# A new order of steps for four attention blocks: context work in smaller pieces, norms on one engine, key stacks in two parts

## The chip, the cores and the metric

The kernel runs on one Trainium2 chip, on all 8 cores; each core does one sequence of the batch of 8 and nothing is exchanged. The metric is the device time of the slowest core in microseconds (us). A matmul runs on TensorE (PE), reductions and norms on VectorE (DVE), exponentials and copies out of PSUM on ScalarE (ACT), some elementwise work on GpSimd (POOL); SyncE (SP) starts the DMA transfers.

## The reference, cut to what matters

The token rows `x` (256 x 128 per core) pass through four blocks with the context `ctx` (1601 x 128 per core) and one condition row `cond`:

```
x = L0(x): layer norm, one-head attention over ctx, router over 3 experts, gate
x = L1(x): x + gate * self_attention(mod(ln(x))); x + cross_attention(ln(x), ln(ctx)); x + gate * mlp(mod(ln(x)))   # tanh gelu
x = L2(x): x + self_attention(ln(x)); x + cross_attention(ln(x), ctx, mask); x + mlp(ln(x))                         # erf gelu
x = L3(x): x + cross_attention(ada_ln(x), ada_ln(ctx))
attention(q, k, v): 16 heads of width 8, softmax(q k^T / sqrt(8)) v over 256 or 1601 keys
```

The two self attentions and three cross attentions are "units" 0 to 4: units 0 and 2 are self attentions (256 keys), units 1, 3 and 4 cross attentions (1601 keys). One MLP follows unit 1 and one follows unit 3.

## The kernel before, in words

Each core keeps all 256 rows in two halves of 128. A unit's heads are 8 pairs in two batches of 4 pairs, so each unit has 4 batches of maxima: (half 0, batch 0), (0, 1), (1, 0), (1, 1).

- Norm: `norm` on DVE (L1506) makes mean and variance, a bit-trick guess of the inverse root and three Newton steps; for the (block, half) pairs in `ON_POOL` the Newton steps and the last scaling run on POOL (L883, L884, `end_norm` L723). `turn_x` (L950) transposes the normed half, ACT writes it to `xT` (L1329).
- Queries: `query` (L1144) gives a 128x128 product, ACT and DVE split it into three bf16 parts (L1407, L1705 to L1707), `stack_parts` (L905) places them on 64 rows per head by 0/1 matmuls, and ACT copies the stack out (L1425). Two of the 64 rows carry the negated row maximum, and the keys have ones there. In self units the keys go the same way (`self_keys`, `self_stack`, L1434), where ACT adds those ones as a bias.
- Maxima: for each head and chunk of 401 keys `maximum` (L1181) makes scores in one of three PSUM banks (the ring) and DVE reduces them (L1679). 32 of them make a batch of a cross unit. Then `negated` (L1600 to L1602) and `neg` (L1197, ACT L1442) write the negated maxima into the query stack.
- Turns: `scores` (L1208) makes 8 tiles of transposed scores in one of two wide PSUM buffers (`st`), ACT takes the exponential of 128x1024 in one instruction (L1449), `values` (L1229) multiplies with values and ones. A cross half has 26 turns, 13 a batch; `take` (L1455) copies the sums out. The turns of a batch need its maxima.
- Behind the last turn of a half comes its chain: `spread` (L1241, DVE L1712), `o_turn` (L1248), `project` (L1255), residual and norm (L1723 on), after units 1 and 3 an MLP (`hidden` L1262, ACT gelu L1464, `mlp_out` L905) and another norm, and the next unit's query and stack. The exponential and the gelu need different ScalarE tables; the load (ACT_TABLE_LOAD) stands right before the first use.
- Context work: `ctx_turn` (L923) transposes the normed context, `ctx_keys` (L932, ACT L1301 into `kf` and `k_parts`) and `ctx_values` (L940, ACT L1309) project it, both in pieces of 1024 columns through `st`. POOL splits the keys in parts (`ctx_split`, L869 to L871), SP stores them to an image in DRAM (L769) and loads the stack of the next cross unit (L792).

Every engine goes through one list, `STEPS`, in its order; each takes the steps that concern it. `plan()` makes the list: a model of the engines with the durations in `COST` emits at each point the step that could start first, with ranks (chains first, then `neg`, `values`, and maxima or scores according to `NEEDED_AHEAD`, the lead in turns that the maxima should keep over the exponentials). Context steps are `extras`: each has a due time (unit, half, turn), and goes in earlier where the model sees a gap for it. The table only sets the order.

Of the kernel before, what the change touches and what calls it, by code (L numbers as in the profile page):

```python
# [30 lines left out]
I32 = mybir.dt.int32  # L31
# [18 lines left out]
TURNS_OF_CTX = -(-CT * 128 // TURN)  # L50
# [18 lines left out]
def pieces(u, n):  # L69
# [20 lines left out]
ON_POOL = ((3, 0), (4, 0), (6, 0), (6, 1), (7, 0), (7, 1))  # L90
# [7 lines left out]
NORM_ON_DVE, NORM_ON_POOL = (("DVE", 3.3),), (("DVE", 1.5), ("POOL", 2.9))  # L98
COST = {
    "turn": (0.2, ("ACT", 0.47)), "query": (0.25, ("ACT", 0.7), ("DVE", 0.85)), "self_keys": (0.25, ("ACT", 0.7), ("DVE", 0.85)),  # L100
    "self_values": (0.25, ("ACT", 0.3)), "self_stack": (1.5, ("ACT", 1.4)), "stack": (0.75, ("ACT", 0.6)),
    "max": (0.13, ("DVE", 0.52)), "self_max": (0.16, ("DVE", 0.66)), "negated": (None, ("DVE", 0.62)),
    "neg": (0.07, ("ACT", 1.2)), "scores": (0.36, ("ACT", 1.03)), "values": (0.57,), "take": (None, ("ACT", 0.4)),
    "spread": (0.6, ("DVE", 0.6)), "o_turn": (0.2, ("ACT", 0.3)), "project": (0.25,), "mlp_out": (1.0,),
    "hidden": (1.0, ("ACT", 1.17)), "ctx_values": (1.6, ("ACT", 0.85)), "ctx_turn": (0.6, ("ACT", 1.1)),
    "ctx_keys": (1.75, ("ACT", 2.15)), "ctx_split": (None, ("POOL", 3.0)), "ctx_ratio": (None, ("POOL", 11.0)),
    "gates": (0.5, ("DVE", 1.0)), "biases": (1.0, ("DVE", 0.9)), "add_bias": (None, ("POOL", 5.0)),
}
DRAIN, HOP, LOAD = 0.2, 0.06, 17.0
AT_ONCE = 0.08  # L110
NEEDED_AHEAD = 2
# [11 lines left out]
def plan():  # L123
# [46 lines left out]
    add(("proto_norm",))  # L170
    busy = {"PE": 0.0, "DVE": 5.5, "ACT": 0.0, "POOL": 8.0}
# [11 lines left out]
    def needs(step):  # L183
# [7 lines left out]
        if name == "self_stack":  # L191
            return [("self_keys", *step[1:])]
        if name == "stack":
            return [("query", u, step[2])]
        if name in ("max", "self_max"):
            keys_ = ([("self_stack", u, h) for h in range(HALVES)] if u in SELF_UNITS else [("k_loaded", u)])
            return keys_ + [("stack", u, step[2], step[3] * BP // GP)]
# [110 lines left out]
    extras += [(("ctx_values", 4, c), ("take", 2, *last), (3, 1, 10 + 5 * c)) for c in range(TURNS_OF_CTX)]  # L308

    def extra(until=None, gap=None):  # L310

        while extras:
# [13 lines left out]
    while len(summed) < len(turns) or any(chains):  # L326
# [170 lines left out]
def build(nc, A, out):  # L497
    with ExitStack() as ctx:
# [119 lines left out]
        to_stack = bits[:, D:].rearrange("p (k a m n) -> p k a m n", k=2, a=PAIRS, m=3)  # L618
# [269 lines left out]
        def _(pe):  # L888
# [27 lines left out]
            def ctx_turn(step):  # L916
# [9 lines left out]
            def project_ctx(step, c, weight, src):  # L926

                buf = free_turn(step)
                end = min((c + 1) * TURN, NC)
                for a in range(c * TURN, end, 512):  # L930
                    b = min(a + 512, end)
                    ins = pe.matmul(buf[:, a - c * TURN:b - c * TURN], weight, src[:, a:b], start=True, stop=True)  # L932
                ins.then_inc(st_full, 1)

            def project_ctx_rows(step, c, weight, src):

                buf = free_turn(step)
                for t in range(8 * c, min(8 * c + 8, CT)):
                    r, at = rows_in(t), (t - 8 * c) * D
# [218 lines left out]
            def stack_parts(step, kind, made_by, pairs):  # L1158
# [107 lines left out]
            def mlp_out(step):  # L1266
# [16 lines left out]
                        "self_stack": lambda step: stack_parts(step, 1, ("self_keys", *step[1:]), range(PAIRS)),  # L1283
# [7 lines left out]
        def _(act):  # L1291
# [168 lines left out]
            def hidden(step):  # L1460
                _, m, s = step
                buf = turn_is_full(act, step)
                for n in range(FF // D):
# [12 lines left out]
                        "scores": scores, "take": take, "o_turn": o_turn, "hidden": hidden}  # L1476
# [5 lines left out]
        def _(dve):  # L1482
# [12 lines left out]
            def inverse_root_guess(y, var, eps, v, minus_half, a):  # L1495
# [7 lines left out]
                link(dve.tensor_scalar(a.bitcast(I32), v.bitcast(I32), 1, None, ALU.logical_shift_right))  # L1503
                return dve.tensor_scalar(y.bitcast(I32), a.bitcast(I32), -1.0, float(0x5f3759df), ALU.mult, ALU.add)  # L1504
# [237 lines left out]
def constants():  # L1742
# [16 lines left out]
    to_stack = b[:, D:].reshape(128, 2, PAIRS, 3, D)  # L1759
# [63 lines left out]
```

## Time and profile before

| | |
|---|---|
| median of 3 runs | 517.0 us (513.01 to 517.08) |
| the profiled execution | 515.73 us, span of its slowest core 513.9 us |
| spans of the 8 cores | 507.4 to 513.9 us |
| PE busy | 424.0 us, 83% of the span |
| DVE busy | 306.3 us, 60% |
| ACT busy | 289.1 us, 56% |
| POOL busy | 91.2 us, 18% |

The profiled execution is one run; its time holds 1.8 us around the span. A stage table (busy time of each engine between two moments) and the timeline are what tells which engine sets the pace of a stage; busy shares of the whole span mix stages with different limits. Moments are us from the span's start on core 3.

### The profile page before, as it was taken

The numbers are of one execution on the slowest core, as the hardware profiler recorded it, in microseconds if no ns is written. First come the engines' busy times: TensorE is split into PE (matmuls) and PEld (weight loads), VectorE is DVE, ScalarE is ACT, GpSimd is POOL, SyncE is SP. The second block draws the span as 40 slices with busy tenths as digits, with TensorE's granted clock in tenths as the row PEclk, the third lists the DMA queues.
The fourth block names the chain that finished last, engine by engine and source line by source line (L and its number), as shares of the span: only waits on it lengthen the run. The fifth ranks groups of instructions, "written<-read, shape, count | busy, mean of one in ns | idle before, by whom it ended". The sixth has DMA issues, their size and how long they took to land.

```text
span 513.9 us, 13672 instructions; the slowest of 8 cores (507.4 to 513.9 us)
## 1 busy us (share of the span) xinstructions
PE 424.0 (83%) x5522; PEld 264.7 (51%) x5522; DVE 306.3 (60%) x802; ACT 289.1 (56%) x406; POOL 91.2 (18%) x135
## 2 busy tenths in 40 slices
PE   1779959687899889877657789998897989889986
PEld 1468746366145446555643542544564646546643
DVE  2571366625979586620248479867853694679910
ACT  2311345564048676876536621767676737758785
POOL 2920524870000072200000000003422002200000
PEclk9988779578659897989767955989997986979989
DMA  7983000466000056400000000002470000000000
GB/s 216 309 272 87 0 1 2 96 158 197 0 1 3 1 134 167 153 3 1 1 0 2 2 1 0 3 3 66 129 254 5 4 1 1 3 1 3 8 3 8
DMA packets 9152, 29.56 MB, mean 58 GB/s; under 512 B 1010, under 2 KB 2035, under 8 KB 8580
## 3 DMA queue, kind: packets, MB, share of 16 engines
q1 hardware_dynamic: 9092, 28.69, 19.6%
q8 instruction: 47, 0.77, 0.6%
q14 instruction: 13, 0.11, 0.1%
HBM read 21.12 MB, written 9.20 MB: 59 GB/s over the span
## 4 chain that ended last, share of the span: by engine, by line
PE 59%; DVE 17%; ACT 15%; issue 7%; DMA 1%; SPq 1%; ACTq 0%
PE banks L1229 16%; DVE chunk_max L1679 10%; PE banks L1181 9%; PE st L1208 8%; ACT probs L1449 6%; PE st L905 4%; PE st L940 3%; ACT q_stack L1442 2%; PE banks L1241 2%; PE st L932 2%; PE st L1063 2%; PE banks L1047 1%; PE banks L1144 1%; PE banks L905 1%; DMA columns<-in_columns 1%
## 5 line engine op out<-in xcount | busy, mean ns | idle before, releaser
L1679 DVE TENSOR_REDUCE chunk_max<-banks 128x1 f32<-128x401 f32 (+1 forms) x384 | 195.3, 566 | 53.3 <-PE banks L1181 50.3
L1449 ACT ACTIVATE probs<-st 128x1024 f32<-128x1024 f32 x172 | 172.7, 1023 | 48.3 <-PE st L1208 45.3
L1229 PE MATMUL banks<-probs,v_ones 128*16 128x128 f32 (+1 forms) x2752 | 119.0, 296 | 11.8 <-ACT probs L1449 10.1
L1181 PE MATMUL banks<-k_stack,q_stack 64*128 64x401 bf16 (+1 forms) x384 | 116.5, 379 | 14.1 <-DVE chunk_max L1679 9.0
L1229 PEld LDWEIGHTS banks<-probs,v_ones 128*16 128x16 f32 (+1 forms) x2752 | 63.9, 101 | 45.2 <-ACT probs L1449 26.6
L1208 PE MATMUL st<-q_stack,k_stack 64*128 64x128 bf16 (+1 forms) x1248 | 72.8, 232 | 4.7 <-ACT q_stack L1442 3.0
L1181 PEld LDWEIGHTS banks<-k_stack,q_stack 64*128 64x128 bf16 x384 | 30.7, 97 | 74.6 <-issue 71.4
L1208 PEld LDWEIGHTS st<-q_stack,k_stack 64*128 64x128 bf16 (+1 forms) x1248 | 49.9, 101 | 23.6 <-issue 15.7
L869 POOL TENSOR_TENSOR kf<-kf,k_parts 128x401 f32<-128x401 f32 (+1 forms) x12 | 11.4, 948 | 210.0 <-ACT k_parts L1301 210.0
L1442 ACT ACTIVATE q_stack<-banks 8x512 bf16<-8x512 bf16 x40 | 23.6, 589 | 44.0 <-PE banks L1197 43.4
L1712 DVE RECIPROCAL den_inv<-banks 128x16 f32<-128x16 f32 x10 | 2.6, 257 | 47.9 <-PE banks L1241 47.9
L905 PE MATMUL st<-parts,const_bits 128*128 128x128 bf16 x336 | 26.0, 244 | 5.5 <-DVE parts L1707 3.7
L1685 DVE TENSOR_REDUCE chunk_max<-banks 128x2 f32<-128x512 f32 x32 | 20.6, 684 | 12.4 <-PE banks L1191 12.3
L905 PEld LDWEIGHTS st<-parts,const_bits 128*128 128x128 bf16 x336 | 23.7, 112 | 8.2 <-DVE parts L1707 5.3
L883 POOL TENSOR_SCALAR root<-rstd,root 128x1 f32<-128x1 f32 x18 | 6.1, 341 | 80.5 <-DVE rstd L1504 79.3
L1191 PE MATMUL banks<-self_stack,q_stack 64*128 64x256 bf16 x64 | 12.2, 334 | 5.5 <-DVE chunk_max L1685 3.0
L1723 DVE TENSOR_TENSOR x<-x,banks 128x128 f32<-128x128 f32 x12 | 3.4, 286 | 22.3 <-PE banks L905 12.4
L940 PE MATMUL st<-main_weights,ctxT 128*128 128x128 f32 (+1 forms) x78 | 15.5, 380 | 0.0
L835 POOL TENSOR_SCALAR k_parts<-ctx_rows,ctx_mv,ctx_rstd 128x128 f32<-128x128 f32 (+1 forms) x13 | 10.3, 811 | 29.0 <-DVE ctx_rstd L1541 29.0
L940 PEld LDWEIGHTS st<-main_weights,ctxT 128*128 128x128 f32 (+1 forms) x78 | 14.5, 283 | 1.2 <-ACT probs L1449 0.4
L1241 PE MATMUL banks<-const,o_sums 128*128 128x36 f32 x80 | 11.1, 286 | 4.3 <-ACT o_sums L1455 3.9
L1705 DVE TENSOR_TENSOR whole<-whole,parts 128x128 f32<-128x128 f32 x14 | 4.1, 289 | 16.8 <-ACT parts L1408 16.8
(211 smaller groups left out, 461.4 us busy)
## 6 DMA issues: line engine op xcount, KB each, us to landing
k_stack<-stack_image SPq DMA_DIRECT2D x6, 1601.0 KB, 11.6
stack_image<-k_parts SPq DMA_DIRECT2D x18, 400.2 KB, 5.8
main_weights<-in_weights_main SPq DMA_DIRECT2D x1, 2304.0 KB, 23.2
stack_image<-in_fixed_rows SPq DMA_DIRECT2D x8, 200.1 KB
const_bits<-in_const_bits SPq DMA_DIRECT2D x1, 1568.0 KB, 27.2
k_stack<-in_weights_proto SPq DMA_DIRECT2D x1, 1408.0 KB, 11.9
k_stack<-in_weights_sequence SPq DMA_DIRECT2D x1, 1284.5 KB, 16.0
ctx_rows<-in_ctx_rows SPq DMA_DIRECT2D x1, 832.0 KB, 8.3
```

The source lines that it names most:

```text
L869: link(pool.tensor_tensor(kf[:, at], kf[:, at], k_parts[:, 0, at], ALU.subtract))
L905: ins = pe.matmul(dst, lhs, rhs, start=(n == 0), stop=(n == len(pairs) - 1), skip_group_check=True)
L940: ins = pe.matmul(buf[0:r, at:at + D], src[:, 128 * t:128 * t + r], weight, start=True, stop=True, skip_group_check=True)
L1181: pe.matmul(free_bank(step)[:, 0:n], q_stack[head, pair, half(s)], stack(u)[head, pair, c * MXW:c * MXW + n], start=True, stop=True).then_ ...
L1191: ins = pe.matmul(buf[:, k * T:(k + 1) * T], q_stack[head, pair, half(s)], stack(u)[head, pair, 0:T], start=True, stop=True, skip_group_ch ...
L1208: ins = pe.matmul(buf[0:r, at:at + QH], stack(u)[head, BP * b + i, t * 128:t * 128 + r], q_stack[head, BP * b + i, half(s)], start=True, s ...
L1229: ins = pe.matmul(ob[32 * k:32 * k + VW, (at % 2) * T + par * QH:(at % 2) * T + (par + 1) * QH], vx[VALUES_OF[u]][0:r, t, head, :], probs[ ...
L1241: ins = pe.matmul(heads[:, b, par], o_sums[:, b, half(par)], pick[:, par], start=True, stop=True, skip_group_check=True)
L1442: ins = act.activation(q_stack[at, BP * b:BP * (b + 1), half(s)], buf[at, 0:QH].unsqueeze(1).to_broadcast([MAXROWS, BP, QH]), ACT.Copy)
L1449: act.activation(p, buf, ACT.Exp, scale=SCALE8).then_inc(st_read, 1)
L1679: dve.tensor_reduce(chunk_max[:, i, par, c:c + 1], buf[:, 0:min(MXW, NC - c * MXW)], AX.X, ALU.max).then_inc(ring_read["dve"], 1)
L1685: dve.tensor_reduce(chunk_max[:, 2 * i:2 * i + 2, par, 0], buf.rearrange("p (k n) -> p k n", k=2), AX.X, ALU.max).then_inc(ring_read["dve" ...
```

## The change

- `COST`, `DRAIN`, `NEEDED_AHEAD` (2 to 4) and the rules for extras are new: `plan()` gives another order. An extra goes into a gap only if ACT is free for it too, and gaps behind maxima are measured by DVE. The due times of the context steps move.
- Context work goes in pieces of `CTXW` = 512 columns: 4 steps in place of 2, the last of 65 columns.
- `ON_POOL` is empty: all norms are finished on DVE.
- `self_stack` is a step for each group of 4 pairs; the ones of the maximum rows come from one more matmul of one row per pair, not from ACT's bias, and ACT copies each group with one instruction.
- `gelu_set` after the last turn of unit 1 loads the gelu table early, `exp_set` after the last gelu of the first MLP loads the exponential's.
- The guess of the inverse root takes one instruction less.

```diff
-TURNS_OF_CTX = -(-CT * 128 // TURN)
+CTXW = 512
+TURNS_OF_CTX = -(-CT * 128 // CTXW)
...
-ON_POOL = ((3, 0), (4, 0), (6, 0), (6, 1), (7, 0), (7, 1))
+ON_POOL = ()
...
-    "max": (0.13, ("DVE", 0.52)), "self_max": (0.16, ("DVE", 0.66)), "negated": (None, ("DVE", 0.62)),
+    "max": (0.15, ("DVE", 0.51)), "self_max": (0.21, ("DVE", 0.66)), "negated": (None, ("DVE", 0.66)),
...
+COST_OF_PART = {"ctx_values": 3 * ((1.03, ("ACT", 0.6)),) + ((0.3, ("ACT", 0.27)),),
+                "ctx_turn": 3 * ((0.56, ("ACT", 0.6)),) + ((0.15, ("ACT", 0.27)),),
+                "ctx_keys": 3 * ((0.87, ("ACT", 1.2)),) + ((0.15, ("ACT", 0.5)),)}
...
-NEEDED_AHEAD = 2
+NEEDED_AHEAD = 4
+GAP_OVER, ACT_OVER = 0.0, 0.5
...
+        if step == ("hidden", 0, HALVES - 1):
+            add(step)
+            return emit(("exp_set",))
...
-    extras += [(("ctx_ratio",), ("take", 1, 0, 0), (1, 0, 8))]
-    extras += [(("ctx_keys", 3, c), ("take", 1, 0, 0), (1, 0, 12 + 5 * c)) for c in range(TURNS_OF_CTX)]
-    extras += [(("ctx_split", 3, c), None, (1, 0, 18)) for c in range(CHUNKS)]
+    extras += [(("ctx_keys", 3, c), None, (1, 0, 8 + 4 * c)) for c in range(TURNS_OF_CTX)]
+    extras += [(("ctx_split", 3, c), None, (1, 0, 20)) for c in range(CHUNKS)]
+    extras += [(("ctx_ratio",), ("take", 1, 0, 0), (1, 0, 20))]
     extras += [(("ctx_values", 3, c), ("take", 1, *last), (3, 0, 0)) for c in range(TURNS_OF_CTX)]
-    extras += [(("ctx_turn", "L3", c), None, (3, 0, 5 + 5 * c)) for c in range(TURNS_OF_CTX)]
-    extras += [(("ctx_keys", 4, c), ("take", 2, *last), (3, 0, 15 + 5 * c)) for c in range(TURNS_OF_CTX)]
+    extras += [(("ctx_turn", "L3", c), None, (3, 0, 4 + c)) for c in range(TURNS_OF_CTX)]
+    extras += [(("ctx_keys", 4, c), None, (3, 0, 8 + 4 * c)) for c in range(TURNS_OF_CTX)]
...
             if until is not None and due <= until or cost is None or gap is not None and start_of(step) is not None and (
-                    start_of(step) - busy["PE"] + cost <= gap):
+                    start_of(step) - busy["PE"] + cost <= gap and busy["ACT"] + act <= act_free):
...
+            if (u, s, n) == (1, HALVES - 1, TURNS[u] - 1):
+                emit(("gelu_set",))
...
                 buf = free_turn(step)
-                end = min((c + 1) * TURN, NC)
-                for a in range(c * TURN, end, 512):
-                    b = min(a + 512, end)
-                    ins = pe.matmul(buf[:, a - c * TURN:b - c * TURN], weight, src[:, a:b], start=True, stop=True)
-                ins.then_inc(st_full, 1)
+                a, b = c * CTXW, min((c + 1) * CTXW, NC)
+                pe.matmul(buf[:, 0:b - a], weight, src[:, a:b], start=True, stop=True).then_inc(st_full, 1)
...
-                    ins = accumulate(buf[:, n * QH:(n + 1) * QH],
-                                     [(to_stack[:, kind, pair, part, :], parts[:, kind, step[2], part, :]) for part in range(3)])
+                    products = [(to_stack[:, kind, pair, part, :], parts[:, kind, step[2], part, :]) for part in range(3)]
+                    if kind:
+                        products += [(max_rows[:, n, :], ones_row)]
+                    ins = accumulate(buf[:, n * QH:(n + 1) * QH], products)
...
-                s = step[2]
-                buf = turn_is_full(act, step).rearrange("p (g j n) -> p j g n", g=GROUPS, j=GP)
-                dst = self_stack[:, :, half(s)].rearrange("p (g j) n -> p j g n", j=GP)
-                for j in range(GP):
-
-                    ins = act.activation(dst[:, j], buf[:, j], ACT.Identity, bias=const[:, CONST_MAX + j:CONST_MAX + j + 1])
-                ins.then_inc(st_read, 1)
+                _, u, s, g = step
+                buf = turn_is_full(act, step)[:, 0:GP * QH].rearrange("p (a n) -> p a n", n=QH)
+                act.activation(self_stack[:, GP * g:GP * (g + 1), half(s)], buf, ACT.Copy).then_inc(st_read, 1)
...
-                link(dve.tensor_scalar(a.bitcast(I32), v.bitcast(I32), 1, None, ALU.logical_shift_right))
-                return dve.tensor_scalar(y.bitcast(I32), a.bitcast(I32), -1.0, float(0x5f3759df), ALU.mult, ALU.add)
+
+                return dve.tensor_scalar(y.bitcast(I32), v.bitcast(I32), -0.5, float(0x5f3759df), ALU.mult, ALU.add)
```

What this moves shows at three places. The first is on PE, at the start of unit 1's maxima (L1181): L940 is `ctx_values` of unit 1, L950 to L905 the second half's turn, query and stack. Before:

```order
L940 MATMUL st<-main_weights,ctxT1 128x128 x4
L940 MATMUL st<-main_weights,ctxT1 65x128
L905 MATMUL st<-parts,const_bits 128x128 x24
L950 MATMUL banks<-const,xn 128x128
L1144 MATMUL banks<-xT,main_weights 128x128
L905 MATMUL st<-parts,const_bits 128x128 x24
L1181 MATMUL banks<-k_stack,q_stack 128x401 x6
L1181 MATMUL banks<-k_stack,q_stack 128x398 x2
L1181 MATMUL banks<-k_stack,q_stack 128x401 x6
L1181 MATMUL banks<-k_stack,q_stack 128x398 x2
```

Now (line numbers are the changed kernel's; L955 is `ctx_keys` of unit 3, L962 `ctx_values`, L930 the stack, L1205 a maximum):

```order
L972 MATMUL banks<-const,xn 128x128
L1166 MATMUL banks<-xT,main_weights 128x128
L955 MATMUL st<-ctxT0,main_weights 128x512
L930 MATMUL st<-parts,const_bits 128x128 x24
L1205 MATMUL banks<-k_stack,q_stack 128x401 x3
L955 MATMUL st<-ctxT0,main_weights 128x512
L1205 MATMUL banks<-k_stack,q_stack 128x401 x2
L955 MATMUL st<-ctxT0,main_weights 128x512
L1205 MATMUL banks<-k_stack,q_stack 128x401
L1205 MATMUL banks<-k_stack,q_stack 128x398 x2
L955 MATMUL st<-ctxT0,main_weights 128x65
L1205 MATMUL banks<-k_stack,q_stack 128x401 x6
```

The keys of unit 3, 1601 columns, stood before between turns of unit 1's first half, in two pieces; now they stand in the first batch, one piece ahead of the last query stack and three between maxima.

The second is on PE where unit 3's maxima end and unit 4's begin: L1197 is the last `neg` of unit 3, L1208 and L1229 are turns, L950 and L1144 unit 4's turn and query, L940 `ctx_values` of unit 4. Before:

```order
L950 MATMUL banks<-const,xn 128x128
L1208 MATMUL st<-q_stack,k_stack 128x128 x16
L1144 MATMUL banks<-xT,main_weights 128x128
L1229 MATMUL banks<-probs,v_ones1 16x128 x8
L940 MATMUL st<-main_weights,ctxT1 128x128 x4
L940 MATMUL st<-main_weights,ctxT1 65x128
L1208 MATMUL st<-q_stack,k_stack 128x128 x8
L1229 MATMUL banks<-probs,v_ones1 16x128 x8
L905 MATMUL st<-parts,const_bits 128x128 x24
L1229 MATMUL banks<-probs,v_ones1 16x128 x8
L1181 MATMUL banks<-k_stack,q_stack 128x401 x3
```

Now (L930 is the second part of unit 4's query stack, L1221 the last `neg` of unit 3, L1232 and L1253 are turns, L1205 is a maximum, of unit 3 up to the first row of 128x398 behind L1253, of unit 4 after it):

```order
L930 MATMUL st<-parts,const_bits 128x128 x12
L1253 MATMUL banks<-probs,v_ones1 16x128 x8
L1205 MATMUL banks<-k_stack,q_stack 128x398
L1205 MATMUL banks<-k_stack,q_stack 128x401 x2
L1232 MATMUL st<-q_stack,k_stack 65x128 x8
L1205 MATMUL banks<-k_stack,q_stack 128x401
L1221 MATMUL banks<-const_bits,neg_cols 128x128
L1253 MATMUL banks<-probs,v_ones1 16x128 x8
L1205 MATMUL banks<-k_stack,q_stack 128x401 x3
L1205 MATMUL banks<-k_stack,q_stack 128x398
L1232 MATMUL st<-q_stack,k_stack 128x128 x8
```

The query stack of unit 4 is now made before unit 3's last maxima are through, its values stand at the start of unit 3, and unit 4's maxima follow those of unit 3 at once.

The third is on ACT, in the chain of the second half behind unit 1 (L1309 and L1311 take out the values of unit 3, L1301 the context of unit 4, L1329 the turned rows, L1464 the gelu). Before:

```order
L1458 ACTIVATE o_norm<-banks 128x128
L1309 ACTIVATE v_ones1<-st 128x128x8
L1309 ACTIVATE v_ones1<-st 128x64x8
L1311 ACTIVATE v_ones1<-st 65x16x8
L1301 ACTIVATE ctxT1<-st,seq_cols 128x1024
L1329 ACTIVATE xT<-banks,seq_cols 128x128
L1301 ACTIVATE ctxT1<-st,seq_cols 128x577
L1464 ACT_TABLE_LOAD
L1464 ACTIVATE hT<-st,columns 128x128 x4
```

Now (L1474 and L1477 are the two early loads, L1335 and L1337 the values, L1355 the turned rows, L1492 the gelu, L1326 the context):

```order
L1474 ACT_TABLE_LOAD
L1474 ACTIVATE set_wanted<-columns 128x1
L1486 ACTIVATE o_norm<-banks 128x128
L1335 ACTIVATE v_ones1<-st 128x64x8 x3
L1355 ACTIVATE xT<-banks,seq_cols 128x128
L1337 ACTIVATE v_ones1<-st 65x16x8
L1492 ACTIVATE hT<-st,columns 128x128 x4
L1477 ACT_TABLE_LOAD
L1477 ACTIVATE set_wanted<-columns 128x1
L1326 ACTIVATE ctxT1<-st,seq_cols 128x512 x3
L1326 ACTIVATE ctxT1<-st,seq_cols 128x65
L1355 ACTIVATE xT<-banks,columns 128x128
L1433 ACTIVATE whole<-banks,columns 128x128
```

Both table loads leave the places right before the gelu and the exponential, and the context for unit 4 goes behind the gelu.

## Rows read from the trace of the kernel before

**Rows 1.** Spans and granted TensorE clock of the cores and dies.
```profile
core 3: 513.9 us, clock 0.838
...
die 0 (median of its cores): 510.4 us, clock 0.840
```

**Rows 2.** Busy time by stage, core 3: us, engines (instructions), clock, DMA, GB/s.
```profile
128.40:144.50 16.10, 14.44 (x35) 3.14 (x32) 15.93 (x35) 0.39 (x1) 0.00 (x0) 0.63 0.00 0
144.50:164.30 19.80, 18.73 (x314) 10.87 (x313) 16.77 (x36) 13.36 (x14) 0.00 (x0) 0.78 0.01 2
164.30:189.70 25.40, 22.37 (x357) 11.39 (x353) 17.61 (x36) 17.67 (x20) 9.31 (x12) 0.93 0.23 50
189.70:221.00 31.30, 28.05 (x450) 18.33 (x445) 21.17 (x55) 22.50 (x34) 6.13 (x16) 0.89 0.51 146
...
241.20:297.60 56.40, 39.37 (x394) 29.04 (x394) 28.19 (x103) 29.11 (x52) 0.00 (x0) 0.75 0.00 1
297.60:317.50 19.90, 18.35 (x60) 6.18 (x59) 16.89 (x38) 2.68 (x6) 0.00 (x0) 0.50 0.00 1
317.50:336.30 18.80, 17.75 (x314) 10.55 (x313) 16.79 (x36) 13.36 (x14) 0.00 (x0) 0.83 0.01 3
336.30:361.90 25.60, 22.80 (x352) 11.97 (x346) 17.43 (x37) 17.82 (x20) 6.05 (x8) 0.93 0.17 50
361.90:390.50 28.60, 24.55 (x427) 16.15 (x427) 19.69 (x49) 20.74 (x26) 8.81 (x20) 1.00 0.50 159
390.50:402.10 11.60, 9.41 (x126) 6.78 (x119) 1.66 (x6) 7.34 (x13) 0.58 (x2) 0.71 0.01 2
402.10:420.10 18.00, 16.46 (x281) 9.59 (x276) 16.83 (x37) 10.79 (x12) 0.00 (x0) 0.98 0.01 3
...
471.40:490.20 18.80, 18.27 (x368) 11.85 (x366) 17.11 (x36) 15.27 (x18) 0.00 (x0) 1.00 0.02 7
490.20:513.90 23.70, 16.54 (x356) 10.06 (x345) 1.40 (x6) 15.79 (x19) 0.00 (x0) 0.88 0.02 5
```

**Rows 3.** Timeline: start us, us taken, engine, line; one turn and the keys.
```profile
86.32 3.01 PE L932 MATMUL st<-ctxT,main_weights 128*128 128x512 f32 x8
...
409.79 0.42 PE L1208 MATMUL st<-q_stack,k_stack 64*128 64x128 bf16 x8
...
410.23 0.63 PE L1229 MATMUL banks<-probs,v_ones 128*16 128x128 f32 x16
```

**Rows 4.** Timeline from the end of unit 3's maxima to the first of unit 4.
```profile
382.35 2.05 PE L940 MATMUL st<-main_weights,ctxT 128*128 128x128 f32 x16
...
385.86 0.29 DVE L1723 TENSOR_TENSOR x<-x,banks 128x128 f32<-128x128 f32 x1 [2.03 <-PE banks L905]
...
389.84 0.79 POOL L723 TENSOR_SCALAR xn<-x,mv,rstd 128x128 f32<-128x128 f32 x1
...
395.72 2.50 PE L940 MATMUL st<-main_weights,ctxT 128*128 128x128 f32 x10
...
402.11 3.46 DVE L1679 TENSOR_REDUCE chunk_max<-banks 128x1 f32<-128x401 f32 x7 [5.09 <-PE banks L1181]
```

**Rows 5.** Timeline of the second half's chain behind unit 1.
```profile
243.28 5.63 PE L940 MATMUL st<-main_weights,ctxT 128*128 128x128 f32 x26
243.53 0.29 DVE L1723 TENSOR_TENSOR x<-x,banks 128x128 f32<-128x128 f32 x1 [1.73 <-PE banks L1255]
...
246.37 0.35 DVE L723 TENSOR_SCALAR xn<-x,mv,rstd 128x128 f32<-128x128 f32 x1
...
249.62 0.27 PE L950 MATMUL banks<-const,xn 128*128 128x128 f32 x1
249.82 1.20 ACT L1301 ACTIVATE ctxT<-st,seq_cols 128x1024 f32<-128x1024 f32 x1
...
252.12 1.28 ACT L1464 ACT_TABLE_LOAD   x1
253.42 1.14 ACT L1464 ACTIVATE hT<-st,columns 128x128 f32<-128x128 f32 x4
```

More of the change, by code:

```diff
@@ L94 @@
 STATS = 4
-NORM_ON_DVE, NORM_ON_POOL = (("DVE", 3.3),), (("DVE", 1.5), ("POOL", 2.9))
+NORM_ON_DVE, NORM_ON_POOL = (("DVE", 3.1),), (("DVE", 1.5), ("POOL", 2.9))
 COST = {
-    "turn": (0.2, ("ACT", 0.47)), "query": (0.25, ("ACT", 0.7), ("DVE", 0.85)), "self_keys": (0.25, ("ACT", 0.7), ("DVE", 0.85)),
-    "self_values": (0.25, ("ACT", 0.3)), "self_stack": (1.5, ("ACT", 1.4)), "stack": (0.75, ("ACT", 0.6)),
-    "max": (0.13, ("DVE", 0.52)), "self_max": (0.16, ("DVE", 0.66)), "negated": (None, ("DVE", 0.62)),
[L103 to L107, printed above, removed]
-}
@@ L109 @@
-DRAIN, HOP, LOAD = 0.2, 0.06, 17.0
+    "turn": (0.3, ("ACT", 0.46)), "query": (0.3, ("ACT", 0.73), ("DVE", 0.9)), "self_keys": (0.3, ("ACT", 0.73), ("DVE", 0.9)),
+    "self_values": (0.3, ("ACT", 0.45)), "self_stack": (1.1, ("ACT", 0.65)), "stack": (0.87, ("ACT", 0.65)),
+    "max": (0.15, ("DVE", 0.51)), "self_max": (0.21, ("DVE", 0.66)), "negated": (None, ("DVE", 0.66)),
+    "neg": (0.1, ("ACT", 1.2)), "scores": (0.36, ("ACT", 1.03)), "values": (0.57,), "take": (None, ("ACT", 0.4)),
+    "spread": (1.0, ("DVE", 0.58)), "o_turn": (0.2, ("ACT", 0.3)), "project": (0.25,), "mlp_out": (1.1,),
@@ L195, in needs @@
         if name in ("max", "self_max"):
[L196 removed]
+            keys_ = ([("self_stack", u, h, step[3] * BP // GP) for h in range(HALVES)] if u in SELF_UNITS else [("k_loaded", u)])
             return keys_ + [("stack", u, step[2], step[3] * BP // GP)]
@@ L244, in emit @@
         assert at is not None, step
-        cost, *after = COST[step[0]]
+        cost, *after = cost_of(step)
         if norm_of(step):
@@ L254, in emit @@
             at += cost + DRAIN
+        wanted = {"scores": "exp", "hidden": "gelu"}.get(step[0])
+        if step[0] in ("gelu_set", "exp_set"):
+            table[0] = step[0][:-4]
         for k, (engine, took) in enumerate(after):
+            if engine == "ACT" and wanted and wanted != table[0]:
+                table[0] = wanted
+                took += TABLE
             if step[0] == "scores" and k == 0 and len(scored) >= 2:
@@ L364, in plan @@
             first = min(found, key=lambda k: (k[1], k[0]))
-            if extra(gap=first[1] - busy["PE"] + 0.3):
+            gap, act_free = first[1] - busy["PE"] + GAP_OVER, first[1] + cost_of(first[2])[0] + DRAIN + ACT_OVER
+            if first[2][0] in ("max", "self_max"):
+                gap, act_free = max(gap, busy["DVE"] - busy["PE"] - 0.2), act_free + 3.0
+            if extra(gap=gap, act_free=act_free):
                 continue
@@ L375, in plan @@
             biases_.pop(0)
-            while biases_ and COST[biases_[0][0]][0] is None:
+            while biases_ and cost_of(biases_[0])[0] is None:
                 emit(biases_.pop(0))
@@ L1306, in out_rows @@
                 buf = turn_is_full(act, step)
-                first, end = 8 * c, min(8 * c + 8, CT)
+                first, end = 4 * c, min(4 * c + 4, CT)
                 whole_ = end - first - (end == CT)
-                ins = act.activation(dst(first, whole_, 128), split(buf[:, 0:whole_ * D]), ACT.Copy)
+                if whole_:
+                    ins = act.activation(dst(first, whole_, 128), split(buf[:, 0:whole_ * D]), ACT.Copy)
                 if end == CT:
@@ L1758, in constants @@
     b[np.arange(D), np.arange(D)] = one
-    to_stack = b[:, D:].reshape(128, 2, PAIRS, 3, D)
+    to_stack = b[:, D:D + 2 * PAIRS * 3 * D].reshape(128, 2, PAIRS, 3, D)
+    max_rows = b[:, D + 2 * PAIRS * 3 * D:].reshape(128, GP + 1, D)
+    max_rows[0, GP] = one
+    for j in range(GP):
+        for par in range(2):
+            at = 64 * par + MAXROW + MAXPARTS * j
+            max_rows[0, j, at:at + MAXPARTS] = one
     for kind in range(2):
```

49 lines of the change are left out of this document (30 added, 19 removed).

## The prediction

> **What bounds the kernel now.** I read the spans of the cores first, then the busy time by stage, then the timeline where two stages do not look alike. Core 3 is the slowest, at 513.9 us and clock 0.838, and its die has a median span of 510.4 at 0.840 [rows 1], so core 3 is not held back by something of its own. All moments below are of core 3.
>
> The stages of [rows 2] are cut where the last maximum of a batch ends. Three kinds show.
> - First batches of units 1 and 3 (128.4 to 144.5, 297.6 to 317.5): 32 maxima and no turns. DVE is busy 15.93 of 16.1 us; a maximum costs it about 0.48 us. PE waits for it, at a clock of 0.63 and 0.50.
> - Plain batches (144.5 to 164.3, 317.5 to 336.3, 471.4 to 490.2): 32 maxima with 13 turns in 19.8, 18.8 and 18.8 us, mean 19.1. PE is busy for 18.27 of the last 18.8. The scores of a turn take 0.42 us and its values 0.63 [rows 3], so 13 turns are 13.7 us, and the 5.1 us left are 0.16 us for each maximum. DVE has 2 us to spare. So PE sets the pace here, and no order makes these stages much shorter.
> - Disturbed batches. 164.3 to 189.7 and 336.3 to 361.9 are plain batches with the next cross unit's keys in them, 25.4 and 25.6 us. 189.7 to 221.0 and 361.9 to 390.5 hold a half's chain (31.3 and 28.6). 390.5 to 402.1 has 3 turns and almost no DVE work, 1.66 us, before unit 4's maxima can start. The tail, 490.2 to 513.9, has turns alone.
> Unit 2, 241.2 to 297.6, is a chain in which PE, DVE and ACT wait in turn; none is busy for more than 39.37 of 56.4 us [rows 2].
>
> So about 19 us a batch is a floor, and what an order can win lies in the batches above it, in the gap at 390.5 and in unit 2.
>
> **The change part by part.**
>
> (a) Keys of units 3 and 4 leave the plain batches. 25.4 + 25.6 - 2 x 19.1 = 12.8 us [rows 2]. That is more than the keys' own PE time, 3.01 us for 1601 columns [rows 3], because each 1024-column piece also holds ACT for two copies while exponentials wait. I take -12.8; the weaker end is the PE time alone, 2 x 3.0, so -6.0.
>
> (b) They come back elsewhere. Keys of unit 3 go into unit 1's first batch (first order piece), values of unit 4 into unit 3's first batch, keys of unit 4 into unit 2's self maxima. Each is three full pieces and a short one. A full piece is 3.01 x 512 / 1601 = 0.96 us of PE, and twice that, 1.92, at the half clock of the 297.6 stage. Three full banks give DVE 3 x 0.48 = 1.44 us of work, but PE regains lead only by 0.48 less some 0.33 for a maximum at half clock, 0.15 each, and only two or three maxima stand between pieces. So six pieces between maxima cost some 1.0 us each, between 0 (all hidden) and 1.92; the three that stand in waits of a query's or key's split some 0.3 each. Sum +7, from 0 to 9 x 1.92 = +17. No row of before has such pieces in a DVE-bound batch, so both ends stay in the range.
>
> (c) The gap at 390.5. In the second order piece unit 4's query stack stands before unit 3's last maxima and its own maxima follow. The 11.6 us go; 3 turns in them remain to be done, 3 x 1.05 = 3.2, as do the query, stack and negation, about 2.5. That is -5.9, between 0 (the same waits come later) and -11.6. What is late next is PE, which the following stage shows at 16.46 of 18.0 us. Also 2.05 us of unit 4's values leave the stage before [rows 4]: -2.0. The 2.50 us of the second piece were in the gap already counted.
>
> (d) Norms on DVE. With POOL, residual to normed rows took 385.86 to 390.63, 4.8 us [rows 4]; on DVE 243.53 to 246.72, 3.2 us with `xn` ending at 246.37 + 0.35 [rows 5]. Six norms are 1.6 us sooner each but put some 2.2 us each on DVE, queued before maxima. In the chain stages DVE is busy 21.17 of 31.3 us, so it has room, and turns stand in front of the next chain step, so little of the gain shows. I take -1, from -9.6 (all six on the path) to +5 (DVE work shows in part). The instruction less in the root is some 0.2 us in each norm on the path and is in that number.
>
> (e) Unit 2's chain [rows 5]. `xn` is ready at 246.72 but turned at 249.62: PE was in the 5.63 us of values from 243.28 and then in a context turn. Now three pieces (24 of 26 records, 5.2 us) stand before the turn: -1.1. `xT` waited on ACT for the context copy, 249.82 to 251.02: -1.0, since that copy now stands behind the gelu (third order piece). The gelu load at 252.12 lies open, 1.28 us, and the exponential's load behind the first negation of unit 2 likewise: the early loads fall into the waits of ACT for `spread` and `mlp_out`, -2.6. Self stacks: 8 more small matmuls for each half, against one copy for each 4 pairs in place of four for all; I count that at 0, within 1 us. Sum -4.7, from 0 to -7.
> By the Trainium skill, page "ScalarE: Activation LUTs", section "What ACT_TABLE_LOAD costs", a switch of table is about 2.66 us with its drain, so the two would be worth 5.3 us, not 2.6, if both drains were open. The row shows the gelu starting at 253.42, right behind a load of 1.28 that began at 252.12; the time of a drain shows nowhere, and the sum goes by the row.
>
> (f) Unit 0 (before 128.4): the same stacks and norms in a new order. -1, within 3 either way. Unit 1's keys are still split by POOL and loaded before its maxima, and its last query stack is what these wait for.
>
> (g) A lead of 4 turns instead of 2. The last maxima end with 17 turns left instead of 14. In the tail 13 turns took some 17 us, 1.27 each, limited by ACT, against 1.05 of PE time in a plain batch: 3 x 0.2 = +0.7. Between turns there are now 50 groups of three or more maxima where there were 28. The third needs a bank that DVE must free; one wait could be up to 0.48 us. With DVE 2 us under PE in a plain batch most find a bank free: I take +0.1 for each of 22, together +3 with the tail; the upper end is 22 x 0.48 = +10.6.
>
> Sum: -12.8 + 7 - 5.9 - 2.0 - 1 - 4.7 - 1 + 3 = -17.4. The profiled execution took 515.73 us, of it 513.9 span and 1.8 around it; 515.7 - 17.4 = 498.3. It is 1.3 us under the median of the runs, 517.0, so I say 499.
>
> **The rivals.**
>
> Work conserved. If PE is the bound wherever maxima and turns run, moving the keys moves their cost: (a) and (b) cancel, and the keys that leave a batch at 25.4 make the first batch longer by 6. For it: PE is over 90% busy in every such stage. Against it: in the keyed batches PE is busy 22.37 of 25.4, so 3 us of each are waits [rows 2], and DVE is the bound in first batches. It leaves -17.4 + 5.8 = -11.6, and if (c) comes back half, -8: 508.
>
> Ring stalls, the slower side. Pieces at half clock and groups of three starve DVE: each piece costs its full 1.92 us (+10 over my sum) and each of the 50 groups one DVE maximum, 0.48 (24 - 2 = +22 over it). Against it: in the plain batches DVE has slack. It would give 499 + 32 = 531; a wait of some 0.15 us for each group with full pieces makes it even with 517. From 0.35 us a group it alone eats the gain.
>
> The change does little: the clock. The stage at 297.6 runs at 0.50, plain batches at 0.78 to 1.00, with 19.8 us at 0.78 and 18.8 at 1.00 [rows 2]. If the new order leaves more stretches at the low level, each of 8 interleaved batches could lose 1 us and the pieces stay dear: 498 + 8 + 8 = 514, no change.
>
> A faster clock. Pieces of fp32 matmuls could fill PE in the two first batches so that it is granted full speed there; the six pieces would then cost 0.5 us less each and plain batches would start at full clock (1 us each for the three that do not): about 493. By the Trainium skill, "TensorE: Matmul & The Clock Gate", the section on the HAM clock gate, activity releases the throttle; in [rows 2] the stage at 297.6 has PE busy 18.35 of 19.9 us with a maximum every 0.6 us and is still at 0.50, so record time alone is no measure of it.
>
> **How the numbers follow.** A difference of 1%, 5.2 us, is about what a measurement of this kernel can tell from none. My forecast, 492 to 506: 0.55. Faster clock, 493 and less: 0.13. Work conserved, around 508: 0.20, of it 0.03 within 1%. Little change, around 514: 0.07. Ring stalls: 0.05, slower. Faster by over 1%: 0.55 + 0.13 + 0.17 = 0.85; within 1%: 0.10; slower by over 1%: 0.05. The range reaches down to 485, where (b) is hidden (-7) and the gap and the norms give 7 more, and up to 511, where work is conserved and (g) is at half its upper end; outside lie some 0.2.
>
> **What would show each step.** (a) second and third batches of units 1 and 3 in about 19 us. (b) first batches of units 1 and 3 in 18 to 22 us, with DVE waiting behind context matmuls. (c) no stage without maxima between units 3 and 4. (d) DVE busy some 13 us more, POOL less. (e) unit 2 some 5 us shorter before its maxima, no table load right before its first exponential. (g) a tail of 26 to 28 us; idle of PE behind DVE's maxima well above 10 us over the run would speak for ring stalls. The forecast is wrong if keyed batches stay above 22 us or first batches go above 24.

## The result

The changed kernel takes 499.65 us (median of 4 runs, 498.73 to 508.73); the kernel before, run beside it, 517.04 us (4 runs, 513.01 to 518.93). The ratio is 0.966, with a 95% interval of 0.961 to 0.970: faster by 3.4%. The forecast was 499, in a range of 485 to 511. Two of the four runs, 508.73 and 499.6, had one die more than 1% longer than the other at a lower clock, and are left out of the ratio.

The profiled execution took 499.7 us, of it 497.9 span. Its cores, with their spans and clocks (before: [rows 1]):

```profile
core 1: 497.9 us, clock 0.877
...
die 0 (median of its cores): 495.4 us, clock 0.881
```

The clock of core 1 is 0.04 above that of core 3 in [rows 1]: part of what PE gained is time at the higher level.

The page of the profile, busy time of each engine:

```profile
PE 421.8 (85%) x5554; PEld 265.0 (53%) x5554; DVE 314.6 (63%) x835; ACT 293.9 (59%) x419; POOL 72.8 (15%) x87
```

PE is busy about as long as before (424.0 us then), DVE 8.3 us more, POOL 18.4 less. So what went is mostly time in which PE waited.

The stage table of core 1, cut where the last maximum of a batch ends (us, PE, PEld, DVE, ACT, POOL busy, clock, DMA share, GB/s):

```profile
135.10:151.40 16.30, 14.68 (x40) 3.77 (x37) 15.66 (x33) 3.48 (x7) 11.07 (x15) 0.75 0.36 82
151.40:171.60 20.20, 18.03 (x290) 10.46 (x289) 16.68 (x35) 12.33 (x13) 8.30 (x11) 0.78 0.74 219
171.60:189.30 17.70, 17.03 (x344) 10.42 (x338) 16.65 (x36) 14.21 (x16) 0.00 (x0) 1.00 0.01 4
189.30:225.30 36.00, 32.29 (x487) 20.91 (x483) 24.60 (x71) 24.86 (x37) 0.00 (x0) 0.95 0.01 3
...
299.90:317.70 17.80, 15.15 (x73) 5.79 (x72) 16.77 (x38) 3.80 (x8) 0.00 (x0) 0.79 0.24 96
317.70:335.90 18.20, 16.92 (x289) 9.87 (x289) 16.70 (x35) 12.22 (x13) 0.00 (x0) 0.83 0.01 2
335.90:353.60 17.70, 17.03 (x345) 10.42 (x339) 16.66 (x36) 14.29 (x17) 0.00 (x0) 1.00 0.01 3
353.60:384.40 30.80, 27.05 (x453) 17.15 (x449) 23.87 (x68) 22.89 (x32) 0.00 (x0) 1.00 0.01 2
384.40:403.30 18.90, 17.16 (x304) 9.90 (x305) 16.71 (x35) 13.44 (x15) 0.00 (x0) 0.91 0.01 2
...
471.80:497.90 26.10, 19.26 (x404) 11.73 (x404) 1.41 (x7) 18.27 (x22) 0.00 (x0) 0.87 0.02 5
```

Most stages of [rows 2] are cut a little later, where the first maximum of the next batch starts. Cut as above, the third and fourth batches of unit 1 and the fourth of unit 3 were, before, on core 3:

```profile
163.70:188.60 24.90, 21.87 (x334) 11.06 (x335) 17.07 (x37) 17.16 (x20) 8.42 (x11) 0.93 0.23 52
188.60:221.00 32.40, 29.14 (x473) 19.06 (x473) 22.20 (x57) 23.26 (x34) 7.02 (x17) 0.89 0.50 141
...
360.70:390.50 29.80, 25.51 (x447) 16.59 (x444) 20.79 (x52) 21.77 (x27) 9.94 (x21) 1.00 0.49 156
```

The reader is to see three things. The two batches that held keys (171.6 and 335.9) are at 17.7 us where both took 24.9 before (unit 3's from 335.8 to 360.7). No stage without maxima is left between 353.6 and 403.3, where [rows 2] have the 11.6 us at 390.5. And the chain stage at 189.3 is longer than before, 36.0 against 32.4, with PE busy 3.2 us more.

One core can mislead, so I cut all 8 cores of both profiles at the same instructions and took the median of each stage. In us, before and after:

| stage | before | after | change |
|---|---|---|---|
| start to the first self maximum of unit 0 | 82.3 | 89.9 | +7.6 |
| from there to unit 1's first maximum | 45.4 | 43.6 | -1.8 |
| first batches of units 1 and 3 | 15.5, 19.2 | 16.1, 17.6 | +0.6, -1.6 |
| third batches, which held the keys | 24.8, 23.3 | 17.7, 17.7 | -7.1, -5.6 |
| chain stages of units 1, 3, 4 | 32.4, 29.4, 31.4 | 35.2, 31.0, 30.8 | +2.8, +1.6, -0.6 |
| tail of unit 1 to its take; on to unit 2's first maximum | 19.4, 27.9 | 18.5, 24.5 | -0.9, -3.4 |
| unit 2's maxima to unit 3's first | 29.5 | 31.3 | +1.8 |
| gap between units 3 and 4 | 11.1 | 0.6 | -10.5 |
| first batch of unit 4 | 17.5 | 18.3 | +0.8 |
| four plain batches | 77.7 | 75.7 | -2.0 |
| last tail to its take; end | 18.4, 5.4 | 19.9, 5.6 | +1.5, +0.2 |

The changes add up to -16.6; the two profiled executions differ by 515.73 - 499.7 = 16.0.

### The profile page after: what moved, and what is told of

It reads as the page before. It is cut to its first block, busy times and chain, and to the rows that moved or that the text cites. A ratio compares the mean times of both kernels' runs of the same rounds, so it can differ in the third digit from the quotient of the medians.

```text
span 497.9 us, 13766 instructions; the slowest of 8 cores (492.2 to 497.9 us)
## 1 busy us (share of the span) xinstructions
PE 421.8 (85%) x5554; PEld 265.0 (53%) x5554; DVE 314.6 (63%) x835; ACT 293.9 (59%) x419; POOL 72.8 (15%) x87
## 4 chain that ended last, share of the span: by engine, by line
PE 60%; DVE 19%; ACT 7%; issue 6%; DMA 4%; POOL 2%; SPq 1%; POOLq 0%; ACTq 0%
PE banks L1253 15%; PE banks L1205 11%; DVE chunk_max L1707 10%; PE st L1232 7%; PE st L930 6%; ACT probs L1471 4%; PE st L962 2%; PE banks L930 2%; PE st L1085 2%; DMA stack_image<-k_parts 2%; PE banks L1265 2%; DMA k_stack<-stack_image 2%; PE banks L1069 1%; PE banks L1166 1%; DMA columns<-in_columns 1%
## 5 line engine op out<-in xcount | busy, mean ns | idle before, releaser
L1471 ACT ACTIVATE probs<-st 128x1024 f32<-128x1024 f32 x172 | 173.3, 1024 | 48.1 <-PE st L1232 45.5
L1253 PE MATMUL banks<-probs,v_ones 128*16 128x128 f32 (+1 forms) x2752 | 117.4, 293 | 7.7 <-ACT probs L1471 5.4
L1205 PE MATMUL banks<-k_stack,q_stack 64*128 64x401 bf16 (+1 forms) x384 | 107.6, 361 | 18.1 <-DVE chunk_max L1707 12.7
L1253 PEld LDWEIGHTS banks<-probs,v_ones 128*16 128x16 f32 (+1 forms) x2752 | 63.9, 100 | 36.5 <-ACT probs L1471 19.1
L1205 PEld LDWEIGHTS banks<-k_stack,q_stack 64*128 64x128 bf16 x384 | 30.8, 94 | 79.7 <-issue 73.9
L1232 PE MATMUL st<-q_stack,k_stack 64*128 64x128 bf16 (+1 forms) x1248 | 69.2, 226 | 0.7 <-ACT q_stack L1464 0.7
L1232 PEld LDWEIGHTS st<-q_stack,k_stack 64*128 64x128 bf16 (+1 forms) x1248 | 46.4, 99 | 15.3 <-issue 9.9
L1464 ACT ACTIVATE q_stack<-banks 8x512 bf16<-8x512 bf16 x40 | 23.6, 589 | 28.5 <-PE banks L1221 28.0
L930 PE MATMUL st<-parts,const_bits 128*128 128x128 bf16 x336 | 30.3, 237 | 3.0 <-DVE parts L1735 2.8
L930 PEld LDWEIGHTS st<-parts,const_bits 128*128 128x128 bf16 x336 | 22.0, 106 | 9.4 <-DVE parts L1735 5.7
L962 PE MATMUL st<-main_weights,ctxT 128*128 128x128 f32 (+1 forms) x78 | 14.7, 354 | 0.0
L1265 PE MATMUL banks<-const,o_sums 128*128 128x36 f32 x80 | 12.6, 308 | 2.0 <-ACT o_sums L1483 2.0
L1751 DVE TENSOR_TENSOR x<-x,banks 128x128 f32<-128x128 f32 x12 | 3.4, 286 | 17.1 <-PE banks L1279 8.4
L962 PEld LDWEIGHTS st<-main_weights,ctxT 128*128 128x128 f32 (+1 forms) x78 | 13.5, 262 | 0.9 <-issue 0.5
L1265 PEld LDWEIGHTS banks<-const,o_sums 128*128 128x128 f32 x80 | 11.4, 219 | 4.4 <-ACT o_sums L1483 3.4
L1451 ACT ACTIVATE q_stack<-st 128x512 bf16<-128x512 f32 x16 | 9.6, 597 | 5.9 <-PE st L930 5.7
```

Source lines behind the costliest of these rows:

```text
L930: ins = pe.matmul(dst, lhs, rhs, start=(n == 0), stop=(n == len(pairs) - 1), skip_group_check=True)
L962: ins = pe.matmul(buf[0:r, at:at + D], src[:, 128 * t:128 * t + r], weight, start=True, stop=True, skip_group_check=True)
L1205: pe.matmul(free_bank(step)[:, 0:n], q_stack[head, pair, half(s)], stack(u)[head, pair, c * MXW:c * MXW + n], start=True, stop=True).then_ ...
L1232: ins = pe.matmul(buf[0:r, at:at + QH], stack(u)[head, BP * b + i, t * 128:t * 128 + r], q_stack[head, BP * b + i, half(s)], start=True, s ...
L1253: ins = pe.matmul(ob[32 * k:32 * k + VW, (at % 2) * T + par * QH:(at % 2) * T + (par + 1) * QH], vx[VALUES_OF[u]][0:r, t, head, :], probs[ ...
L1265: ins = pe.matmul(heads[:, b, par], o_sums[:, b, half(par)], pick[:, par], start=True, stop=True, skip_group_check=True)
```

## The experiments

No experiment was run on the chip behind the prediction. What follows rests on the two profiles alone: the same instructions stand in both, at another place or another clock, and that is compared below. A cause that would need a run of its own to be shown is called argued, and the runs that would decide are named.

**The same work, with and without one-row matmuls.** This is the largest thing that I had not forecast. In unit 0, from the first stack to the first self maximum, PE has the same instructions in both kernels, in another order: 96 stack matmuls with 128 rows, the gates' and biases' products, a context turn. The changed kernel adds 16 matmuls of one row, which write the ones of the maximum rows. PE's timeline before, core 3, from the first stack to the first self maximum (start us, us, engine, line, operation, tiles, shapes, count):

```profile
73.98 2.46 PE L905 MATMUL st<-parts,const_bits 128*128 128x128 bf16 x36
...
77.90 2.84 PE L905 MATMUL st<-parts,const_bits 128*128 128x128 bf16 x48
...
80.95 0.48 PE L905 MATMUL banks<-no_key_row,ones 1*128 1x128 f32 x2
81.36 0.71 PE L905 MATMUL banks<-k_stack,spread_cols 128*128 128x128 f32 x4
81.91 0.39 PE L905 MATMUL banks<-main_weights,spread_cols 128*128 128x128 f32 x2
82.13 0.83 PE L905 MATMUL st<-parts,const_bits 128*128 128x128 bf16 x12
82.80 1.04 PE L923 MATMUL st<-const,k_parts 128*128 128x128 f32 x8
83.78 0.39 PE L1191 MATMUL banks<-self_stack,q_stack 64*128 64x256 bf16 x2
```

The stacks run at 2.84 / 48 = 0.059 us a matmul. From first stack to first maximum it is 9.80 us. PE's timeline after, core 1:

```profile
74.12 0.53 PE L930 MATMUL st<-parts,const_bits 128*128 128x128 bf16 x3
74.58 0.28 PE L930 MATMUL st<-const_bits 1*128 1x128 bf16 x1
74.79 0.50 PE L930 MATMUL st<-parts,const_bits 128*128 128x128 bf16 x3
75.22 0.28 PE L930 MATMUL st<-const_bits 1*128 1x128 bf16 x1
...
79.91 2.59 PE L930 MATMUL st<-parts,const_bits 128*128 128x128 bf16 x27
82.43 0.22 PE L930 MATMUL st<-const_bits 1*128 1x128 bf16 x1
82.59 0.34 PE L930 MATMUL st<-parts,const_bits 128*128 128x128 bf16 x3
82.86 0.22 PE L930 MATMUL st<-const_bits 1*128 1x128 bf16 x1
...
85.60 1.68 PE L930 MATMUL st<-parts,const_bits 128*128 128x128 bf16 x24
87.11 0.66 PE L1041 MATMUL banks<-k_stack,spread_cols 128*128 128x128 f32 x4
...
90.97 0.39 PE L1215 MATMUL banks<-self_stack,q_stack 64*128 64x256 bf16 x2
```

From first stack to first maximum it is now 16.85 us, 7.05 more. The gates, biases and the context turn are not the reason: 87.11 to 90.97 is 3.86 us, and the same products before filled 76.56 to 77.90, 80.58 to 82.13 and 82.80 to 83.78, 3.87 us. So the whole 7.05 us lies in the stacks and the 128x128 product (two records) that stands between the halves. The reader can take it apart by the pitch of a pair, three matmuls and one row:
- From 82.43 on a pair comes every 0.43 us. Three plain matmuls take 3 x 0.059 = 0.18. So a row costs 0.25 us, four times a matmul with 128 rows; 16 are 4.0 us.
- From 74.12 on a pair comes every 0.65 us, half as long again. That is the clock, as the windows show.

Windows after, core 1 (columns as in the stage table):

```profile
74.10:79.30 5.20, 5.20 (x34) 2.69 (x31) 1.90 (x8) 1.49 (x5) 0.00 (x0) 0.50 0.00 0
82.40:87.10 4.70, 4.70 (x55) 3.27 (x54) 0.00 (x0) 2.27 (x4) 0.00 (x0) 1.00 0.00 0
218.20:223.20 5.00, 4.91 (x56) 3.43 (x56) 1.50 (x4) 2.65 (x4) 0.00 (x0) 1.00 0.00 0
```

Window before, core 3, from the first stack on:

```profile
73.90:79.20 5.30, 5.30 (x76) 5.23 (x75) 3.53 (x13) 3.61 (x11) 0.00 (x0) 0.94 0.00 2
```

Before, PE was granted 0.94 of its clock over the first stacks, after only 0.50, the lower of the two levels. The rest of the 7.05, about 3.0 us, is that.

Core 1 is not typical here. From first stack to first self maximum the eight cores took 9.80 to 11.13 us before (median 10.05) and 14.58 to 20.52 now (median 19.6). Windows from first stack to first self maximum, core 0 and core 3 after, then core 3 before:

```profile
75.00:89.60 14.60, 14.49 (x146) 10.81 (x145) 4.21 (x17) 6.17 (x14) 0.00 (x0) 0.97 0.01 2
...
70.60:91.10 20.50, 20.50 (x146) 15.02 (x145) 4.17 (x17) 6.25 (x14) 0.00 (x0) 0.58 0.00 1
...
74.00:83.80 9.80, 9.80 (x130) 9.37 (x129) 4.61 (x18) 6.33 (x17) 0.17 (x1) 0.97 0.01 3
```

At an equal clock of 0.97 the stretch is 4.8 us longer: that is the 16 rows, 0.25 to 0.30 us each, and whatever the other order adds. On four cores the clock was 0.58, and that costs another 5.9 us, more than the rows do. That the rows hold the clock down is likely, but not shown. For it: before, all eight cores came to the upper level 0.6 to 3.4 us after the first stack; now seven of them did so only after 7.5 to 17.3 us, though PE ran the same instructions in the 15 us ahead of the first stack. On core 1 the rows leave the weight loads at 2.69 us of 5.20 where they were 5.23 of 5.30, while matmul records fill the window in both. Against it: core 0 rose 1.05 us after its first stack with the same rows, and from 82.4 on core 1 runs the same pattern at 1.00.

The traces of both kernels also tell what makes a row dear. In a pair at full clock the row starts 0.15 us behind the matmul ahead of it, and the next matmul 0.16 us behind the row, where two stack matmuls are 0.056 us apart: the two steps cost, not the row's own work. The same step stands in both kernels wherever the number of rows changes: from the last scores matmul of a turn (64 rows) to its first values matmul (128 rows) it is 0.146 us (median of 59 before and 93 now, at full clock), while a step from a bf16 stack to an f32 product, both with 128 rows, is 0.056 (80.52 to 80.58 before). And the kernel before has a one-row matmul among products of 128 rows, at 80.95 in the first fence above: its two records take 0.20 us each, those of its neighbours 0.11. So the price could have been read before the change.

By the Trainium skill, page "TensorEngine Tiling (Array Packing)", section "Key Properties", a change of tiling mode drains TensorE. The steps of 0.15 us at each change in the number of rows agree in kind; whether each is a change of mode no row here shows.

The window at 218.2, and one like it at 263.5, are unit 2's self stacks: 16 more one-row matmuls at full clock, 8 in unit 1's chain stage and 8 in unit 2's. At 0.25 us they are 2.0 us in each. In return ACT copies a half's stack with two instructions of 0.60 us, where four took 1.57 before; in unit 0's stack stretch PE is busy throughout in both kernels, so there it is worth little.

A run that would settle the price, and the clock with it, was not made. It is one in which that matmul has 128 rows of which 127 are zero:

```diff
-        max_rows = bits[0:1, CONST_BF16 - (GP + 1) * D:].rearrange("p (j n) -> p j n", n=D)
+        max_rows = bits[:, CONST_BF16 - (GP + 1) * D:].rearrange("p (j n) -> p j n", n=D)
```

If the change of rows costs, 32 x (0.25 - 0.06) = 6 us go, and some more with the clock in unit 0: 491 to 494 us is my estimate. If a fourth matmul in a group costs whatever its rows, nothing moves; the steps above speak against that.

**Pieces of keys between maxima.** Timeline after, core 1, unit 1's first batch (in brackets the idle time ahead of DVE's instruction and what ended it):

```profile
134.94 0.51 PE L1205 MATMUL banks<-k_stack,q_stack 64*128 64x401 bf16 x3
...
135.31 2.56 DVE L1707 TENSOR_REDUCE chunk_max<-banks 128x1 f32<-128x401 f32 x5 [2.00 <-PE banks L1205]
...
135.38 1.13 PE L955 MATMUL st<-ctxT,main_weights 128*128 128x512 f32 x2
...
136.86 1.10 PE L955 MATMUL st<-ctxT,main_weights 128*128 128x512 f32 x2
...
138.26 2.98 DVE L1707 TENSOR_REDUCE chunk_max<-banks 128x1 f32<-128x401 f32 x6 [0.39 <-PE banks L1205]
```

The granted clock over the first pieces:

```profile
135.30:138.30 3.00, 2.99 (x10) 0.93 (x9) 2.60 (x6) 1.91 (x4) 0.00 (x0) 1.00 0.00 0
```

Three filled banks give DVE 1.5 us of work. The piece takes 1.13 and two maxima begin right behind it, at 136.44, so DVE stays busy from 135.31 to 137.87. The next maxima come at 137.89 and DVE waits 0.39 us there, the one wait in these pieces. A piece took 1.10 to 1.13, not the 1.92 of the half clock, since these pieces ran at 1.00. The clock of the whole stage is 0.75 where [rows 2] have 0.63, and of unit 3's first batch 0.79 where they have 0.50.

**Waits of the ring.** The list of waits on the chunk maxima, over the span (us, times, longest), before:

```profile
DVE chunk_max L1679 <- PE banks L1181: 50.3, 54, 5.1
...
PE banks L1181 <- DVE chunk_max L1679: 9.0, 35, 0.6
```

and after:

```profile
DVE chunk_max L1707 <- PE banks L1205: 24.7, 32, 5.0
...
PE banks L1205 <- DVE chunk_max L1707: 12.7, 57, 0.6
```

DVE waits half as long for PE's maxima, PE 3.7 us longer for DVE. PE does meet a full ring more often, but it is 22 more times at some 0.17 us each, not at a whole maximum.

**The chain behind unit 1.** Timeline after, core 1:

```profile
244.59 1.28 ACT L1474 ACT_TABLE_LOAD   x1
244.63 1.16 PE L1265 MATMUL banks<-const,o_sums 128*128 128x36 f32 x8 [0.50 <-ACT o_sums L1483]
...
248.14 0.29 DVE L1751 TENSOR_TENSOR x<-x,banks 128x128 f32<-128x128 f32 x1 [1.73 <-PE banks L1279]
...
255.14 1.14 ACT L1492 ACTIVATE hT<-st,columns 128x128 f32<-128x128 f32 x4 [1.09 <-PE st L1286]
256.30 1.28 ACT L1477 ACT_TABLE_LOAD   x1
```

Both table loads now lie beside PE's `spread` and `mlp_out`. From the first residual (L1751, in [rows 5] L1723) to the gelu's start it is 255.14 - 248.14 = 7.00 us, where [rows 5] have 253.42 - 243.53 = 9.89: 2.9 us less.

Not tried either, and so left open: the self stacks in two parts with ACT's bias, the keys back in the third batches at the new order, a lead of 2, the norms on POOL at the new order, the loads at their old place, pieces of 1024 columns. Each would give one term a price of its own; the two profiles give only the sum by stage.

## Why the prediction came out as it did

The total, -17.4 forecast against -16.6 in the stages, is right because misses of both signs cancel. Point by point:

- (a) Keys out of the third batches: -12.8 forecast, -12.7 found. The stage difference was the right source; PE's own 2 x 3.0 us would have been half of it. That the numbers meet so closely is luck: the 25.4 + 25.6 of [rows 2] are 2.9 us above the medians of the same batches (24.8 + 23.3), and both batches came out 1.4 us under the 19.1 that I called a floor. That was no floor. It was the mean of two batches at a clock of 0.78 and 0.83 with 12 exponentials each and one at 1.00 with 14, not of three with 13; now 13 run in 17.7 us at 1.00.
- (b) The keys back elsewhere: +7 forecast, +0.6 - 1.6 + 1.8 = +0.8 found. This term was mis-sized. I priced a piece at the half clock of the 297.6 stage, 1.92 us, and allowed PE to regain only 0.15 us for each maximum; it took 1.1 us and was covered by the banks ahead of it but for 0.39 us. For unit 1's pieces the price came from the wrong stage: unit 1's first batch began at 1.00 before, too, and fell to 0.50 only at 132.6. And a stage's clock did not stay through the change: from 299.9 to 305.0, with unit 4's values in it, unit 3's first batch ran at 1.00. That the added matmuls kept the clock up is argued, not shown.
- (c) The gap: -7.9 forecast with unit 4's values. Found is -10.5 there, +0.8 in the next batch and +1.6 in unit 3's chain stage, -8.1. The chain stage did not take the turns of the gap. It gave up the first piece of unit 4's values (2.05 us) and took unit 4's first query and its stack: PE 25.5 us before and 27.05 now, 16 exponentials in both. The gap's 3 exponentials stand in unit 4's first two batches, 11 and 16 where there were 10 and 14, and yet the second took 0.6 us less: its clock was 0.77 to 0.88 on the eight cores before and is 0.95 to 1.00 now. That gain of clock was in no term.
- (d) The norms: -1 forecast; the other two chain stages gave +2.8 and -0.6. The sign was wrong for unit 1's. DVE is busy 2.4 us more there, but PE 3.2, of which 2.0 are the rows of unit 2's stacks: what the norms cost or gave can't be read out of it. DVE's busy time rose by 8.3 us in all, less than the 13 that six norms were to add.
- (e) Unit 2's chain: -4.7 forecast, -3.4 found up to its first maximum. Its steps hold (2.9 us up to the gelu). What failed is the sentence "I count that at 0, within 1 us" on the self stacks: 8 one-row matmuls are 2.0 us in this stage alone. I took them at the 0.06 us of their neighbours.
- (f) Unit 0: -1 within 3 forecast, +7.6 - 1.8 = +5.8 found. The same sentence failed here, and twice over: 16 rows at 0.25 us or a little more, and the clock at 0.50, which on the median core cost about as much again. It is the step that came out beyond its own bounds.
- (g) The lead of 4: +3 forecast. The last tail and the end gave +1.7 (the tail's stage is 26.1 us as forecast, 26 to 28), the plain batches and unit 1's tail -2.9; together -1.2. The price for a fuller ring, 22 x 0.1, was somewhat under PE's 3.7 us of added waits, but that waiting doesn't show in the batches' length.

The rivals. Work conserved is out: the keys left the third batches and their first batches together got shorter. Ring stalls are out: PE's waits for DVE rose by 3.7 us, not by 20. "Little change" is out. The faster clock came in part: first batches at 0.75 and 0.79, third batches at 1.00 where core 3 had 0.93, but the second batches of units 1 and 3 are still at 0.78 and 0.83, and unit 0 went the other way. Without (f) the total would have been 499.7 - 5.8 = 493.9, close to that rival's 493.

## What to carry to other kernels

Price a new small instruction by its form, not by its neighbours': here a matmul of one row among matmuls of 128 cost four of them. Look first whether that form already stands somewhere in the trace, as the one-row matmul at 80.95 did. A stage that is longer than its like was here a better measure of what moving work out of it gives than the busy time of the work, but its like must hold the same work at a known clock. And when stages are compared, compare sums of the same instructions first, as between first stack and first maximum above, and on every core: core 1 alone showed 7.05 us there, the median core 9.5.

## What the runs showed of the hardware that I had not expected

- One-row matmuls between 128-row ones: 0.25 us each at full clock, with 0.06 for a 128-row one. A step between 64 and 128 rows, in each turn, costs about as much as one between 128 and 1: 0.146 and 0.15 us from start to start.
- PE at the lower clock level, 0.50, for 5.2 us in which its matmul records leave no gap, in a place where the stacks without the rows had 0.94; and the same stretch at 0.97 on one core and 0.58 on four others of one execution.
- A small copy on DVE that takes 14 times its time beside a memset on POOL. Timeline after, core 1:

```profile
94.37 2.87 POOL L877 MEMSET v_ones<- 128x3328 f32 x1
...
94.64 2.64 DVE L1629 CAST neg_cols<-neg_max 128x8 bf16<-128x8 f32 x1
```

  The copy ends 0.04 us behind the memset. Its median over the 20 copies of the run is 0.186 us; before it was 2.11 us beside the same memset. By the Trainium skill, page "SBUF — State Buffer", section "Who interferes with whom", DVE and GpSimd share one port pair and hold it as an exclusive lock; the trace agrees, as the copy waits for the end of the whole memset.
- The table load: 1.28 us, and the instruction right behind it starts 0.02 us after it ends: the gelu of [rows 5] at 253.42 behind a load at 252.12, and in the changed kernel an exponential at 207.32 behind a load at 206.02.
